# Softmax attention on one Trainium2 chip: part of the row sums moved from TensorE to accumulating DMAs

## Chip, cores and metric

The kernel runs as one program on the 8 cores of a Trainium2 chip. Every core works on its own share, and the time is the device time of the slowest core, in microseconds (us). Times of the kernel before come from three runs and from one profiled execution.

## What is computed

The reference is a two-layer network. In layer 0 the attention block is the part that matters here; `x` has 2 images of 256 channels on 48 x 48 positions, so there are N = 2304 keys and 8 heads of 32 channels:

```python
qkv = jnp.einsum('oc,bchw->bohw', w_qkv, x).reshape(B, h, 3 * d, N)
q, k, v = jnp.split(qkv, 3, axis=2)
...
attn = jax.nn.softmax(jnp.einsum('bhdk,bhdq->bhkq', k, q) * SCALE, axis=-2)
out = jnp.einsum('bhdk,bhkq->bhdq', v, attn).reshape(B, C, H, W)
out = out + lepe
```

The softmax runs over the keys. Besides the product of values and probabilities, every query needs the sum of its 2304 unnormalised probabilities, by which the product is divided. `lepe` is a 3 x 3 depthwise convolution of `v`. After it come a projection, a mixture of experts, and a second layer of the same build with window sums in place of the softmax; nothing of these changes.

## The kernel before

The change lies in `softmax_attention` (line 607 on), the stage that fills some 540 us of the span. A core works through 18 **units**. A unit is 256 queries (`QB`) of 4 heads (`QUAD`); 9 units share the keys of one group of heads. A unit is cut into 18 **steps** `kt` of 128 keys (`KT`). For step `i` the engines do this:

- TensorE, `scores(i)` (L803): 16 matmuls give a tile of scores, 128 keys by 4 x 256, in one of two PSUM buffers `s_ps`. It waits until the exponential of step `i - 2` is done (`weighed`).
- ScalarE (L930): the exponential of the tile, into one of six slots (`PROBS`) of the ring `prob` in SBUF.
- TensorE, `values(i)` (L815): the 4 heads' value products, added up in `acc_ps` over the 18 steps.
- The sum over the keys. In twelve steps (0 to 11) GpSimd adds two neighbouring tiles (L1040) into `prob2`, and TensorE adds the pair up with a matrix of ones four steps after the pair's first tile (`pair_sums`, L839). In steps 12 to 17 TensorE does it directly for each tile (`sum_products`, L822). That makes 6 + 6 sums a unit, each of 4 matmuls that the profile records as 8.

TensorE's order is written out by hand. Its iteration `i` is `scores(i + 2)`, then the first of its own **items**, then pair sums that are due, the second item, `values(i)`, and a third item if there is one. Items (`item`, L784) are scores for the next unit that VectorE reduces to the row maxima (L957); there are 41 a unit.

ScalarE's queue holds, between the exponentials, in nearly every unit: `take` at step 1, which copies the finished sums out of PSUM (L868); products of the 3 x 3 convolution at steps 2, 4, 13 and 15 (L919); in units 1 to 16 a piece of the preparation of expert weights at each of steps 5 to 12 (`split`, L878 to L883: eight pieces in odd units, four in even ones); and in four places longer copies (`set_rows`, L894).

GpSimd's queue holds, besides the pairs: additions of those convolution products (`add_product`, L1013), the division of the unit before (`divide`, L1018), and four `remainder`s of the expert weights (L1024). SyncE's queue loads queries, and once the remainders are done it stores 1 MB of prepared weights and loads the next 1 MB (`raw`), which `split` waits for.

A slot of `prob` is free for the exponential six steps later, once its value product is done and, if it belongs to a pair, the pair is added.

`x_cm` is the block's input, two tiles of 128 x 2304 in SBUF. The stage before reads it, `softmax_attention` doesn't, and the projection behind it adds to it.

Of the kernel before, what the change touches and what calls it, by code (L numbers as in the profile page):

```python
# [10 lines left out]
ALU = mybir.AluOpType  # L11
ACT = mybir.ActivationFunctionType
# [3 lines left out]
P = 128  # L16
# [3 lines left out]
CT = C // P  # L20
HEADS, HD = 8, 32
# [581 lines left out]
    return min(UNITS * ITEMS, ITEMS + ahead * ITEMS // KT)  # L603


def softmax_attention(core, qk_dram, v_dram, v_cm, w_tap, b_tap, out_cm, ident, row_valid_dram, experts_in, w_dram, x_sorted, share_dram):

# [8 lines left out]
    w1, w2, ln_g = experts_in  # L616
    PROBS = 6
    PACK = 8
    PAIR_STEPS = (0, 2, 4, 6, 8, 10)
    PAIR_DELAY = 4  # L620
    PAIRED = len(PAIR_STEPS)
# [10 lines left out]
    with ExitStack() as ctx:  # L632
# [2 lines left out]
        vs = [core.sb(ctx, "vs", [P, KT, P]) for _ in range(GROUPS)]  # L635
        ones = core.sb(ctx, "ones", [P, HD])
        prob = core.sb(ctx, "prob", [P, PROBS, QUAD, QB])
        prob2 = core.sb(ctx, "prob2", [P, 2, QUAD, QB])
        taken_sb = core.sb(ctx, "taken_sb", [P, 2, 2 * QB])
        packed = core.sb(ctx, "packed", [QUAD * PACK, 2, QB // PACK])  # L640
# [22 lines left out]
        ks_in = [[core.sem("ks_in") for _ in range(QUAD)] for _ in range(GROUPS)]  # L663
        vs_in = [core.sem("vs_in") for _ in range(GROUPS)]
        rows_set, turned, last_inverted, shares_out = (core.sem(n) for n in ("rows_set", "turned", "last_inverted", "shares_out"))
        block = ctx.enter_context(core.block())

        def pairs_before(step):

            unit, kt = divmod(step, KT)  # L670
            return unit * PAIRED + sum(first <= kt for first in PAIR_STEPS)

        @block.sync
        def _(sp):
# [82 lines left out]
            sp.wait_ge(parts_stored, 16 * PREPARED)  # L757
            sp.wait_ge(zeros_stored, 16 * clear_runs)

        @block.tensor  # L760
        def _(pe):
# [45 lines left out]
            def values(i):  # L807
                unit, kt = divmod(i, KT)
                if kt == 0:

                    pe.wait_ge(taken, unit)
                pe.wait_ge(weighed, i + 1)
                def value_products():
                    for h in range(QUAD):
                        mm = pe.matmul(acc_ps[h * HD:(h + 1) * HD, 0:QB], vs[unit // Q_UNITS][:, kt, h * HD:(h + 1) * HD],  # L815
                                       prob[:, i % PROBS, h], start=kt == 0, stop=kt == KT - 1)
                    return mm

                def sum_products():

                    for h in range(QUAD):
                        mm = pe.matmul(acc_ps[h * HD:(h + 1) * HD, QB:2 * QB], ones[:], prob[:, i % PROBS, h], start=False, stop=False)  # L822
                    return mm

                if kt in PAIR_STEPS or kt - 1 in PAIR_STEPS:
                    mm = value_products()
                elif kt == 0:
                    value_products()
                    mm = sum_products()
# [5 lines left out]
            def pair_sums(unit, slot):  # L835
                pair = unit * PAIRED + slot
# [10 lines left out]
            for i in range(STEPS):  # L847
                if i + 2 < STEPS:
                    scores(i + 2)
                own = list(range(items_by(i - 1), items_by(i)))  # L850
                for n in own[0:1]:
                    item(n)
                late = i % KT - PAIR_DELAY
                if late in PAIR_STEPS:
                    pair_sums(i // KT, PAIR_STEPS.index(late))
# [137 lines left out]
        def _(pool):  # L993
# [40 lines left out]
            for pair in range(UNITS * PAIRED):  # L1034
                unit, slot = divmod(pair, PAIRED)
                i = unit * KT + PAIR_STEPS[slot]
# [3 lines left out]
                pool.tensor_tensor(prob2[:, pair % 2], prob[:, i % PROBS], prob[:, (i + 1) % PROBS], ALU.add).then_inc(paired, 1)  # L1040
                tile, unit_in = divmod(unit, Q_UNITS)
                made = (unit_in - 1) * len(TAP_STEPS) if unit_in else TAP_CHUNKS
                if slot in (1, 2) and TAP_PARTS <= made + slot - 1 < TAP_CHUNKS:
                    add_product(tile, made + slot - 1)
                if unit and slot == 4:
                    divide(unit - 1)
                if unit == Q_UNITS and slot == 5:
                    for quarter in range(4):
                        add_taps(0, quarter)
                if slot == 5 and 1 <= unit <= PREPARED:  # L1050
                    for quarter in range(4):
                        remainder(unit - 1, quarter)
                if slot == 5:
                    for n in (made + 2, made + 3):
                        if TAP_PARTS <= n < TAP_CHUNKS:
                            add_product(tile, n)
            for quarter in range(4):
                add_taps(CT - 1, quarter)

# [1069 lines left out]
def metaformer(nc, ins, out):  # L2129

    with ExitStack() as keep:
# [63 lines left out]
        with ExitStack() as ctx:  # L2195
            v_cm = core.sb(ctx, "v_cm", [P, CT, T])
            with ExitStack() as proj:
# [11 lines left out]
            softmax_attention(core, qk_dram, v_dram, v_cm, small["w_tap"], small["b_tap"], out_cm, ident, ins["row_valid"],  # L2209
                              (ins["L0_ffn_W1"], ins["L0_ffn_W2"], ins["L0_ffn_ln_g"]), w_dram, x_sorted, share_dram)  # L2210
            core.end_phase()
            project_out(core, x_cm, w_proj, small["b_proj"], CT, o_cm=out_cm[:].rearrange("p (k t) -> p k t", k=CT))
# [192 lines left out]
```

## Time and profile before

| what | us |
|---|---|
| three runs, median (lowest to highest) | 1512.97 (1510.77 to 1514.99) |
| profiled execution, span of its slowest core (core 1) | 1508.6 |
| spans of the eight cores | 1491.7 to 1508.6 |
| what lies around that span, against the median of the runs | 4.4 |
| softmax attention, first to last exponential on core 1 | 133.8 to 674.0 |
| one unit there without disturbance (476.3 to 505.3) | 29.0 |

The span runs from the first to the last instruction of the slowest core. A time of the profiled execution as a run would show it is its span plus what lies around it. "Busy" in the profile is the union of the recorded intervals of an engine; matmuls are pipelined and overlap in it, so their cadence has to be read from start times.

### The profile page before, as it was taken

The page shows a single profiled execution, that of the slowest core. Times are in us where ns is not written, and L with a number is a line of the kernel's source. Part 1 is how long each engine was busy: PE and PEld are TensorE (multiplying, and loading weights), DVE is VectorE, ACT ScalarE, POOL GpSimd, SP SyncE. Part 2 cuts the span into 40 slices and gives each one's busy share as a digit, 9 for nine tenths or more (in the row PEclk, how much of TensorE's full clock was granted, in tenths as well). Part 3 has the DMA queues.
Part 4 walks back from the last instruction along what each step waited for, and adds up shares of the span by engine and source line. Part 5 has one row for each costly group of instructions (what it writes and reads, how often), then busy time and mean ns, then how long its engine had stood idle before and what let it go on. Part 6 is the DMA issues. An engine that isn't in the chain of part 4 may idle for free. (4 is left out here: it accounts for less than half of the span.)

```text
span 1508.6 us, 48196 instructions; the slowest of 8 cores (1491.7 to 1508.6 us)
## 1 busy us (share of the span) xinstructions
PE 1245.5 (83%) x21159; PEld 957.1 (63%) x21159; DVE 883.0 (59%) x1587; ACT 809.5 (54%) x1333; POOL 773.4 (51%) x544
## 2 busy tenths in 40 slices
PE   5868999999999999996803999999538569698788
PEld 4533577867776776763503888888325368586566
DVE  3437877778787877813712454454136736455468
ACT  3312778788688888871412566666005626354134
POOL 3043479879787997973272000000634479950154
PEclk9976999999999999997755999999768879899779
DMA  3369122322322223101546677874213652621030
GB/s 116 96 160 258 40 67 91 106 68 71 93 82 91 70 90 106 65 36 38 190 159 227 217 277 262 285 280 159 85 52 92 191 125 64 136 61 31 1 98 31
DMA packets 96658, 179.83 MB, mean 119 GB/s; under 512 B 12880, under 2 KB 79584, under 8 KB 90816
## 3 DMA queue, kind: packets, MB, share of 16 engines
q1 hardware_dynamic: 89248, 112.78, 25.3%
q0 software_dynamic: 7200, 63.97, 12.2%
q8 instruction: 166, 2.72, 0.8%
q14 instruction: 44, 0.36, 0.1%
HBM read 130.60 MB, written 46.01 MB: 117 GB/s over the span
## 5 line engine op out<-in xcount | busy, mean ns | idle before, releaser
L957 DVE TENSOR_REDUCE part_max<-m_ps 128x1 f32<-128x512 f32 (+1 forms) x720 | 417.8, 632 | 121.4 <-PE m_ps L784 119.2
L930 ACT ACTIVATE prob<-s_ps 128x1024 f32<-128x1024 f32 x324 | 330.7, 1026 | 103.8 <-PE s_ps L803 102.6
L1040 POOL TENSOR_TENSOR prob<-prob 128x1024 f32<-128x1024 f32 x108 | 256.5, 2380 | 123.9 <-ACT prob L930 99.8
L784 PE MATMUL m_ps<-ks,qs 96*32 96x512 f16 (+1 forms) x2880 | 274.5, 375 | 14.9 <-DMA ks<-qk_scratch 12.1
L803 PE MATMUL s_ps<-qs,ks 128*32 128x256 f16 x5184 | 226.4, 276 | 17.7 <-ACT prob L930 9.0
L815 PE MATMUL acc_ps<-prob,vs 128*32 128x256 f32 x2592 | 223.5, 383 | 0.5 <-ACT taken_sb L868 0.3
L803 PEld LDWEIGHTS s_ps<-qs,ks 128*32 128x32 f16 x5184 | 170.1, 97 | 67.4 <-ACT prob L930 13.8
L784 PEld LDWEIGHTS m_ps<-ks,qs 96*32 96x32 f16 x2880 | 106.0, 98 | 55.5 <-DVE part_max L957 25.5
L1818 ACT ACTIVATE h<-h_ps,tile_bias 128x256 f32<-128x256 f32 (+1 forms) x208 | 88.0, 423 | 90.1 <-PE h_ps L155 60.9
L815 PEld LDWEIGHTS acc_ps<-prob,vs 128*32 128x32 f32 x2592 | 101.6, 111 | 47.3 <-ACT taken_sb L868 6.4
L1736 POOL DMA_INDIRECT w<-w_scratch,w_row x24 | 22.5, 939 | 210.6 <-PE y_ps L1797 203.7
L1851 DVE TENSOR_TENSOR hl<-h,hh 128x256 f16<-128x256 f32 (+1 forms) x208 | 78.9, 379 | 77.4 <-ACT hh L1824 77.4
L1330 DVE TENSOR_SCALAR kept<-s_ps 128x768 f32<-128x768 f32 x90 | 86.0, 957 | 61.0 <-PE s_ps L1229 61.0
L1300 ACT ACTIVATE kept<-s_ps 128x768 f32<-128x768 f32 x90 | 72.9, 811 | 90.1 <-PE s_ps L1229 90.1
L1229 PE MATMUL s_ps<-qs,ks 124*32 124x192 f16 x2880 | 107.7, 250 | 14.2 <-DMA ks<-in_penalties 7.9
L1244 PE MATMUL acc_ps<-kept,vs 128*32 128x192 f32 x1440 | 106.7, 334 | 4.7 <-issue 4.1
L1229 PEld LDWEIGHTS s_ps<-qs,ks 124*32 124x32 f16 x2880 | 87.9, 97 | 26.9 <-issue 15.9
L153 PE MATMUL h_ps<-x,w 128*128 128x256 f16 (+1 forms) x416 | 102.8, 260 | 1.6
L154 PE MATMUL h_ps<-x,w 128*128 128x256 f16 (+1 forms) x416 | 102.6, 260 | 0.0
L155 PE MATMUL h_ps<-x,w 128*128 128x256 f16 (+1 forms) x416 | 102.4, 259 | 0.0
L1795 PE MATMUL y_ps<-w,hh 128*128 128x256 f16 x344 | 93.8, 273 | 0.0
L1796 PE MATMUL y_ps<-w,hh 128*128 128x256 f16 x344 | 93.8, 273 | 0.0
(290 smaller groups left out, 2587.8 us busy)
## 6 DMA issues: line engine op xcount, KB each, us to landing
raw<-in_L_ffn_W SPq DMA_DIRECT2D x24, 1024.0 KB, 9.2
w_scratch<-parts SPq DMA_DIRECT2D x16, 1024.0 KB, 5.1
ks<-in_penalties SPq DMA_DIRECT2D x12, 504.0 KB
ks<-qk_scratch SPq DMA_DIRECT2D x9, 576.0 KB, 9.5
v_scratch<-v_tok SPq DMA_DIRECT2D x12, 384.0 KB, 2.5
rows<-x_sorted SPq DMA_DIRECT2D x17, 256.0 KB
y_sorted<-y SPq DMA_DIRECT2D x17, 256.0 KB, 4.7
w_in<-in_L_ffn_w SPq DMA_DIRECT2D x16, 256.0 KB, 3.0
```

The source lines that it names most:

```text
L153: pe.matmul(out, w_hi, x_hi, start=first, stop=False)
L154: pe.matmul(out, w_hi, x_lo, start=False, stop=False)
L155: return pe.matmul(out, w_lo, x_hi, start=False, stop=last)
L784: mm = pe.matmul(m_ps[quarter * HD:(quarter + 1) * HD, n % BANKS, 0:size], qs[unit % Q_RING][0:3 * HD, h, first:first + HD], ks[unit // Q_ ...
L803: mm = pe.matmul(s_ps[i % 2][quarter * HD:(quarter + 1) * HD, h], ks[unit // Q_UNITS][:, h, first:first + HD], qs[unit % Q_RING][:, h], st ...
L815: mm = pe.matmul(acc_ps[h * HD:(h + 1) * HD, 0:QB], vs[unit // Q_UNITS][:, kt, h * HD:(h + 1) * HD], prob[:, i % PROBS, h], start=kt == 0, ...
L930: act.activation(prob[:, i % PROBS], s_ps[i % 2][:], ACT.Exp, scale=SCALE).then_inc(weighed, 1)
L957: dve.tensor_reduce(part_max[:, b, h * Q_TILES + tile, run:run + 1], m_ps[:, n % BANKS, 0:KEY_RUNS[run][1]], AX.X, ALU.max).then_inc(item_ ...
L1040: pool.tensor_tensor(prob2[:, pair % 2], prob[:, i % PROBS], prob[:, (i + 1) % PROBS], ALU.add).then_inc(paired, 1)
L1229: mm = pe.matmul(out.rearrange("p (b t) -> p b t", b=OWN_ROWS // BAND), ks[p % 2][:, h, key:key + CELL], queries_of(qs[g][:, h], block), s ...
L1244: mm = pe.matmul(acc_ps[h * HD:(h + 1) * HD, p % 2, 0:QUERIES], vs[g][:, row * CELLS + col, h * HD:(h + 1) * HD], kept[:, n % KEPT, h], st ...
L1795: pe.matmul(out, hh[:, b, m, tok], w2(j % W_RING, 0, m), start=m == 0, stop=False)
```

## The change

Units 0 to 16 form their sums in another way; unit 17 keeps the old one.

- Tiles of steps 0 to 3 are written by ScalarE not into `prob` but into four blocks of 128 x 1024, the **chains**, which lie in the space of `x_cm`. Tiles of steps 4 to 11 go into `prob`, and for each of them GpSimd issues a DMA that adds the tile (512 KB) to chain `kt % 4` (`add_to_chain`). So each chain gets two additions; the second waits until the first has landed.
- TensorE adds each chain up with the ones once (`chain_sums`) in iterations 13 to 16, after that chain's second DMA has landed.
- Tiles 12 and 13, and 14 and 15, are added in pairs on GpSimd; both pairs are summed on TensorE in iteration 17. Tiles 16 and 17 are summed directly. That is 4 + 2 + 2 sums a unit in place of 12.
- The slots of `prob` go round over 14 tiles a unit. A slot that held a chained tile is free only after its DMA has landed too. Steps 0 to 3 of the next unit wait until their chain has been summed.
- On GpSimd, the convolution's additions, the division and the remainders are put between DMAs and pairs in another order.
- After the last chained unit SyncE loads `x_cm` again from the input (2 DMAs of 1152 KB); the stage's end waits for it.

```diff
-    PAIR_STEPS = (0, 2, 4, 6, 8, 10)
+    CHAINS, CHAIN_TILES = 4, 12
+    CHAIN_SUM_FROM = 13
+    CHAINED_UNITS = UNITS - 1
+    PAIRS, LAST_PAIRS = (12, 14), (0, 2, 4, 6, 8, 10)
     PAIR_DELAY = 4
...
+        ring_place = [None if chained(i) and i % KT < CHAINS else i - CHAINS * min(CHAINED_UNITS, i // KT + 1) for i in range(STEPS)]
+        ring_steps = [i for i in range(STEPS) if ring_place[i] is not None]
...
+        def wait_freed(engine, i):
+
+            if ring_place[i] is None:
+                if i >= KT:
+                    engine.wait_ge(chain_summed, i // KT * CHAINS - CHAINS + i % KT + 1)
+                return
+            if ring_place[i] < PROBS:
+                return
+            before = ring_steps[ring_place[i] - PROBS]
+            unit, kt = divmod(before, KT)
+            engine.wait_ge(valued, before + 1)
+            if chained(before):
+                engine.wait_ge(chain_added[kt % CHAINS], 16 * (unit * (CHAIN_TILES // CHAINS - 1) + kt // CHAINS))
+            first = kt - kt % 2
+            if first in pair_steps(unit):
+                engine.wait_ge(paired, pair_number(unit, first) + 1)
...
+            sp.wait_ge(chain_summed, CHAINS * CHAINED_UNITS)
+            for k in range(CT):
+                sp.dma_start(x_cm[:, k], x_dram[0, k * P:(k + 1) * P, :]).then_inc(x_back, 16)
...
-                if kt in PAIR_STEPS or kt - 1 in PAIR_STEPS:
+                if chained(i) or kt - kt % 2 in pair_steps(unit):
                     mm = value_products()
...
+            def chain_sums(unit, x):
+                pe.wait_ge(chain_added[x], 16 * (unit + 1) * (CHAIN_TILES // CHAINS - 1))
+                for h in range(QUAD):
+                    mm = pe.matmul(acc_ps[h * HD:(h + 1) * HD, QB:2 * QB], ones[:], chain[:, x, h], start=False, stop=False)
+                mm.then_inc(chain_summed, 1)
...
+                if unit < CHAINED_UNITS and CHAIN_SUM_FROM <= kt < CHAIN_SUM_FROM + CHAINS:
+                    chain_sums(unit, kt - CHAIN_SUM_FROM)
+                elif kt - PAIR_DELAY in pair_steps(unit):
+                    pair_sums(unit, kt - PAIR_DELAY)
...
+                if unit < CHAINED_UNITS and kt == KT - 1:
+                    for first in PAIRS:
+                        pair_sums(unit, first)
...
-                if i >= PROBS:
-
-                    act.wait_ge(valued, i - PROBS + 1)
-                    act.wait_ge(paired, pairs_before(i - PROBS))
-                act.activation(prob[:, i % PROBS], s_ps[i % 2][:], ACT.Exp, scale=SCALE).then_inc(weighed, 1)
+                wait_freed(act, i)
+                act.activation(prob_of(i), s_ps[i % 2][:], ACT.Exp, scale=SCALE).then_inc(weighed, 1)
...
+            def add_to_chain(i):
+
+                unit, kt = divmod(i, KT)
+                x, turn = kt % CHAINS, kt // CHAINS
+                pool.wait_ge(weighed, i + 1)
+                if turn == 1:
+                    pool.wait_ge(valued, i - CHAINS + 1)
+                else:
+                    pool.wait_ge(chain_added[x], 16 * (unit * (CHAIN_TILES // CHAINS - 1) + turn - 1))
+                pool.dma_start(chain[:, x].rearrange("p h q -> p (h q)"), prob_of(i).rearrange("p h q -> p (h q)"),
+                               accum_op=ALU.add).then_inc(chain_added[x], 16)
```

The order of work on TensorE moves as follows, at the end of a unit (iterations 14 and 15, with the halves of their neighbours). In the rows `L839` is a pair's sum, `L822` a direct one, `L815` the value products, `L803` scores, `L784` and `L774` items. Before:

```order
L803 MATMUL s_ps<-qs,ks 32x256 x16
L784 MATMUL m_ps<-ks,qs 32x512 x4
L839 MATMUL acc_ps<-prob_121,ones 32x256 x4
L784 MATMUL m_ps<-ks,qs 32x512 x4
L822 MATMUL acc_ps<-prob,ones 32x256 x4
L815 MATMUL acc_ps<-prob,vs 32x256 x4
L784 MATMUL m_ps<-ks,qs 32x512 x4
L803 MATMUL s_ps<-qs,ks 32x256 x16
L784 MATMUL m_ps<-ks,qs 32x256 x4
L784 MATMUL m_ps<-ks,qs 32x512 x4
L822 MATMUL acc_ps<-prob,ones 32x256 x4
L815 MATMUL acc_ps<-prob,vs 32x256 x4
```

In the changed kernel, iterations 16 and 17 of a unit; there `L873` is a chain's sum, `L880` two pairs' sums in a row, `L860` a direct one, `L853` values, `L841` scores and `L822` items:

```order
L841 MATMUL s_ps<-qs,ks 32x256 x16
L822 MATMUL m_ps<-ks,qs 32x512 x4
L873 MATMUL acc_ps<-x_cm,ones 32x256 x4
L822 MATMUL m_ps<-ks,qs 32x512 x4
L860 MATMUL acc_ps<-prob,ones 32x256 x4
L853 MATMUL acc_ps<-prob,vs 32x256 x4
L841 MATMUL s_ps<-qs,ks 32x256 x16
L822 MATMUL m_ps<-ks,qs 32x512 x4
L822 MATMUL m_ps<-ks,qs 32x256 x4
L880 MATMUL acc_ps<-prob_121,ones 32x256 x8
L860 MATMUL acc_ps<-prob,ones 32x256 x4
L853 MATMUL acc_ps<-prob,vs 32x256 x4
```

The sums that stood in iterations 4, 6, 8 and 10 are gone, and iterations 13 to 17 hold eight where they held six.

GpSimd's queue of one unit with convolution work, before (`L1040` a pair, `L1013` a convolution addition, `L1018` the division, `L1024` a remainder):

```order
L1040 TENSOR_TENSOR prob_121<-prob 128x1024 x2
L1013 TENSOR_TENSOR tap_sum<-tap_sum,product 128x16x47
L1040 TENSOR_TENSOR prob_121<-prob 128x1024
L1013 TENSOR_TENSOR tap_sum<-tap_sum,product 128x16x47
L1040 TENSOR_TENSOR prob_121<-prob 128x1024 x2
L1018 TENSOR_TENSOR out_cm<-taken_sb,shares 128x256
L1040 TENSOR_TENSOR prob_121<-prob 128x1024
L1024 TENSOR_TENSOR parts<-raw,parts 128x512 x4
L1013 TENSOR_TENSOR tap_sum<-tap_sum,product 128x16x47 x2
```

And in the changed kernel (`L1086` the accumulating DMA, `L1056`, `L1061`, `L1067`, `L1094` in the roles of L1013, L1018, L1024 and L1040):

```order
L1086 DMA x_cm<-prob 128x1024 x2
L1056 TENSOR_TENSOR tap_sum<-tap_sum,product 128x16x47
L1086 DMA x_cm<-prob 128x1024 x2
L1056 TENSOR_TENSOR tap_sum<-tap_sum,product 128x16x47
L1086 DMA x_cm<-prob 128x1024 x2
L1061 TENSOR_TENSOR out_cm<-taken_sb,shares 128x256
L1086 DMA x_cm<-prob 128x1024 x2
L1067 TENSOR_TENSOR parts<-raw,parts 128x512 x2
L1094 TENSOR_TENSOR prob_121<-prob 128x1024
L1067 TENSOR_TENSOR parts<-raw,parts 128x512 x2
L1094 TENSOR_TENSOR prob_121<-prob 128x1024
L1056 TENSOR_TENSOR tap_sum<-tap_sum,product 128x16x47 x2
```

Four pairs have gone, eight DMAs have come, and the last pair now stands behind all of them and behind the four remainders.

## Rows read from the trace of the kernel before

**Rows 1.** The page: busy time by engine, and the span in 40 slices.
```profile
PE 1245.5 (83%) x21159; PEld 957.1 (63%) x21159; DVE 883.0 (59%) x1587; ACT 809.5 (54%) x1333; POOL 773.4 (51%) x544
...
PE   5868999999999999996803999999538569698788
...
PEclk9976999999999999997755999999768879899779
DMA  3369122322322223101546677874213652621030
```

**Rows 2.** Windows: one undisturbed unit; busy PE, PEld, DVE, ACT, POOL, granted clock, DMA share, GB/s.
```profile
476.30:505.30 29.00, 29.00 (x695) 21.07 (x691) 23.92 (x43) 25.41 (x32) 25.12 (x15) 1.00 0.23 77
```

**Rows 3.** Timeline of TensorE, iteration 14 of a unit: start, length, instructions.
```profile
381.35 0.78 PE L839 MATMUL acc_ps<-prob,ones 128*32 128x256 f32 x8
...
382.00 0.78 PE L822 MATMUL acc_ps<-prob,ones 128*32 128x256 f32 x8
382.43 0.78 PE L815 MATMUL acc_ps<-prob,vs 128*32 128x256 f32 x8
...
383.08 0.68 PE L803 MATMUL s_ps<-qs,ks 128*32 128x256 f16 x15
```

**Rows 4.** Timeline of ScalarE in that undisturbed unit: steps 0, 3 and 4, 5, 9, 12, and the next unit's 0.
```profile
476.29 1.02 ACT L930 ACTIVATE prob<-s_ps 128x1024 f32<-128x1024 f32 x1 [0.60 <-PE s_ps L803]
...
481.46 2.00 ACT L930 ACTIVATE prob<-s_ps 128x1024 f32<-128x1024 f32 x2
...
484.17 1.01 ACT L930 ACTIVATE prob<-s_ps 128x1024 f32<-128x1024 f32 x1
...
490.23 1.05 ACT L930 ACTIVATE prob<-s_ps 128x1024 f32<-128x1024 f32 x1
...
494.50 1.07 ACT L930 ACTIVATE prob<-s_ps 128x1024 f32<-128x1024 f32 x1
...
505.28 1.02 ACT L930 ACTIVATE prob<-s_ps 128x1024 f32<-128x1024 f32 x1 [0.61 <-PE s_ps L803]
```

**Rows 5.** Timeline of GpSimd in the same unit.
```profile
484.89 1.81 POOL L1013 TENSOR_TENSOR tap_sum<-tap_sum,product 128x752 f32<-128x752 f32 x1
...
490.78 4.74 POOL L1040 TENSOR_TENSOR prob<-prob 128x1024 f32<-128x1024 f32 x2
495.49 0.72 POOL L1018 TENSOR_TENSOR out_cm<-taken_sb,shares 128x256 f32<-128x256 f32 x1
...
498.52 4.51 POOL L1024 TENSOR_TENSOR parts<-raw,parts 128x512 f16<-128x512 f32 x4
```

**Rows 6.** Timeline of GpSimd behind this stage: DMAs that it issues one after another.
```profile
1081.15 0.95 POOL L2068 DMA_INDIRECT picked<-y_sorted,slot  x1 [0.27 <-issue]
1082.37 0.95 POOL L2068 DMA_INDIRECT picked<-y_sorted,slot  x1 [0.27 <-issue]
```

**Rows 7.** The DMA view, issues over the whole span: KB each, median us to landing.
```profile
raw<-in_L_ffn_W SPq DMA_DIRECT2D x24, 1024.0 KB, 9.2
...
x_cm<-in_x SPq DMA_DIRECT2D x2, 1152.0 KB, 7.7
...
shares<-share_scratch SPq DMA_DIRECT2D x68, 32.0 KB, 1.8
```

**Rows 8.** Windows: the stage of the experts; an end of a weight load; a stall; columns as in rows 2.
```profile
960.00:990.00 30.00, 29.79 (x305) 26.80 (x304) 14.93 (x33) 19.39 (x54) 2.81 (x3) 1.00 0.81 276
509.00:511.00 2.00, 2.00 (x49) 1.18 (x47) 2.00 (x4) 2.00 (x3) 1.50 (x1) 1.00 1.12 339
511.00:513.00 2.00, 0.80 (x24) 0.58 (x23) 0.69 (x2) 0.66 (x2) 1.45 (x1) 1.00 0.14 25
208.00:212.00 4.00, 2.46 (x32) 2.11 (x35) 1.29 (x2) 1.83 (x2) 2.88 (x2) 0.60 0.08 18
```

**Rows 9.** Waits in the stage (133.8 to 676): us in total, times, longest.
```profile
PEld s_ps L803 <- issue: 9.1, 11, 3.2
...
ACT prob L930 <- POOL prob L1040: 0.6, 2, 0.3
```

More of the change, by code:

```diff
@@ L637, in softmax_attention @@
         prob = core.sb(ctx, "prob", [P, PROBS, QUAD, QB])
+        chain = x_cm[:].rearrange("p k t -> p (k t)")[:, 0:CHAINS * QUAD * QB].rearrange("p (x h q) -> p x h q", x=CHAINS, h=QUAD)
         prob2 = core.sb(ctx, "prob2", [P, 2, QUAD, QB])
@@ L665, in softmax_attention, with chained, pair_steps, pair_number @@
         rows_set, turned, last_inverted, shares_out = (core.sem(n) for n in ("rows_set", "turned", "last_inverted", "shares_out"))
+        chain_added = [nc.alloc_semaphore(name=f"chain_added{x}") for x in range(CHAINS)]
+        chain_summed, x_back = core.sem("chain_summed"), core.sem("x_back")
         block = ctx.enter_context(core.block())
-        def pairs_before(step):
-            unit, kt = divmod(step, KT)
-            return unit * PAIRED + sum(first <= kt for first in PAIR_STEPS)
+        def chained(i):
+            unit, kt = divmod(i, KT)
+            return unit < CHAINED_UNITS and kt < CHAIN_TILES
+        def pair_steps(unit):
+            return PAIRS if unit < CHAINED_UNITS else LAST_PAIRS
+        def pair_number(unit, first):
+            return unit * len(PAIRS) + pair_steps(unit).index(first)
+        ring_place = [None if chained(i) and i % KT < CHAINS else i - CHAINS * min(CHAINED_UNITS, i // KT + 1) for i in range(STEPS)]
+        ring_steps = [i for i in range(STEPS) if ring_place[i] is not None]
+        def prob_of(i):
+            return chain[:, i % KT] if ring_place[i] is None else prob[:, ring_place[i] % PROBS]
+        def wait_freed(engine, i):
[13 more added lines that the diff above has]
+                engine.wait_ge(paired, pair_number(unit, first) + 1)
         @block.sync
@@ L821, in sum_products @@
                     for h in range(QUAD):
-                        mm = pe.matmul(acc_ps[h * HD:(h + 1) * HD, QB:2 * QB], ones[:], prob[:, i % PROBS, h], start=False, stop=False)
+                        mm = pe.matmul(acc_ps[h * HD:(h + 1) * HD, QB:2 * QB], ones[:], prob_of(i)[:, h], start=False, stop=False)
                     return mm
-                if kt in PAIR_STEPS or kt - 1 in PAIR_STEPS:
+                if chained(i) or kt - kt % 2 in pair_steps(unit):
                     mm = value_products()
-                elif kt == 0:
-                    value_products()
-                    mm = sum_products()
                 else:
@@ L833, in values, with pair_sums @@
                 mm.then_inc(valued, 1)
-            def pair_sums(unit, slot):
-                pair = unit * PAIRED + slot
+            def chain_sums(unit, x):
[3 more added lines that the diff above has]
+                mm.then_inc(chain_summed, 1)
+            def pair_sums(unit, first):
+                pair = pair_number(unit, first)
                 pe.wait_ge(paired, pair + 1)
@@ L1033, in _, with add_pair @@
             pool.memset(zero[:], 0.0).then_inc(zero_set, 1)
-            for pair in range(UNITS * PAIRED):
-                unit, slot = divmod(pair, PAIRED)
-                i = unit * KT + PAIR_STEPS[slot]
+            def add_to_chain(i):
+                unit, kt = divmod(i, KT)
+                x, turn = kt % CHAINS, kt // CHAINS
[6 more added lines that the diff above has]
+                               accum_op=ALU.add).then_inc(chain_added[x], 16)
+            def add_pair(unit, first):
+                i, pair = unit * KT + first, pair_number(unit, first)
                 pool.wait_ge(weighed, i + 2)
@@ L1039, in _ @@
                     pool.wait_ge(summed, pair - 1)
-                pool.tensor_tensor(prob2[:, pair % 2], prob[:, i % PROBS], prob[:, (i + 1) % PROBS], ALU.add).then_inc(paired, 1)
-                tile, unit_in = divmod(unit, Q_UNITS)
[L1042 to L1056, printed above, removed]
+                pool.tensor_tensor(prob2[:, pair % 2], prob_of(i), prob_of(i + 1), ALU.add).then_inc(paired, 1)
@@ new lines, in remainders, with products @@
+            def remainders(unit, quarters):
+                if 1 <= unit <= PREPARED:
+                    for quarter in quarters:
+                        remainder(unit - 1, quarter)
+            def products(unit, numbers):
+                tile, unit_in = divmod(unit, Q_UNITS)
+                for n in numbers:
+                    at = (unit_in - 1) * len(TAP_STEPS) + n
+                    if unit_in and TAP_PARTS <= at < TAP_CHUNKS:
+                        add_product(tile, at)
+            for unit in range(CHAINED_UNITS):
+                for kt in range(CHAINS, CHAIN_TILES):
+                    add_to_chain(unit * KT + kt)
+                    if kt in (CHAINS + 1, CHAINS + 3):
+                        products(unit, [(kt - CHAINS) // 2])
+                    if unit and kt == 9:
+                        divide(unit - 1)
+                remainders(unit, (0, 1))
+                add_pair(unit, PAIRS[0])
+                remainders(unit, (2, 3))
+                if unit == Q_UNITS:
+                    add_taps(0, 0)
+                    add_taps(0, 1)
+                add_pair(unit, PAIRS[1])
+                products(unit, (2, 3))
+                if unit == Q_UNITS:
+                    add_taps(0, 2)
+                    add_taps(0, 3)
@@ L1057, in _ @@
+            for slot, first in enumerate(LAST_PAIRS):
+                add_pair(CHAINED_UNITS, first)
+                if slot in (1, 2):
+                    products(CHAINED_UNITS, [slot - 1])
+                if slot == 4:
+                    divide(CHAINED_UNITS - 1)
+            products(CHAINED_UNITS, (2, 3))
             for quarter in range(4):
```

12 lines of the change are left out of this document (5 added, 7 removed).

## Prediction

> **What bounds the kernel now.** The page first [rows 1]: over the span no engine is full, but in the slices of softmax attention TensorE stands at nine tenths at the full granted clock, and the DMA engines at one to three tenths. A window over one undisturbed unit [rows 2] has TensorE busy in all of its 29.00 us, ScalarE 25.4 and GpSimd 25.1. Busy time of pipelined matmuls overlaps, so the cadence comes from the timeline of TensorE [rows 3]: a pair's sum starts at 381.35, the direct sum behind one item at 382.00, the value products at 382.43, with one more item the scores at 383.08. So a block of sums, values or scores takes 0.43 us and an item some 0.22, with no hole between them. A unit of 18 scores, 18 values and 12 sums is then 48 x 0.435 = 20.9 us, and its 41 items, some shorter, are the other 8.1. TensorE streams through and is the bound; what is removed there counts in full, until another engine or a transfer is late.
>
> In the waits of the stage [rows 9] TensorE's weight loads lost 9.1 us to "issue", in stretches where its queue had nothing to wait for, and ScalarE waited 0.6 us in all for GpSimd: pairs are no limit today.
>
> **The change on TensorE.** Units 0 to 16 lose 4 sums of 12: 4 x 0.435 = 1.74 us each, 29.6 us in 17 units. A unit would take 27.3.
>
> **ScalarE takes a part back.** The four sums that go stood in iterations 4 to 10; the end of the unit gets two more. I set the clock to zero where the exponential of step 4 ends, 481.46 + 2.00 = 483.46 [rows 4]. In this unit, an odd one with eight pieces of weight preparation, step 12's exponential ends at 495.57, 12.1 us later. TensorE needed 8 x 1.31 + 4 x 0.435 = 12.2 for the same steps, and will need 10.5 (a step without a sum is (27.3 - 8 x 0.435) / 18 = 1.32). ScalarE is then 1.6 us behind. Two score buffers give TensorE a lead of 2 x 1.31 less 0.6 for scores and 1.03 for the exponential, about 0.9. So each of 8 odd units gives back some 0.75, together 6 us. Even units have four pieces and are covered.
>
> **GpSimd's queue.** It loses four pairs (4.74 us for two [rows 5], so 2.37 each) and gains eight DMA issues. No row has a plain DMA from GpSimd. The nearest are its indirect ones [rows 6]: 0.95 busy, and 1.22 from start to start. I take c = 1.1 per issue, between 0.95 (the gap hides behind neighbours) and 1.22. What counts is not the queue's sum but its last pair, tiles 14 and 15, for which TensorE waits in iteration 17. From zero the queue runs 8 issues, 2 convolution additions of 1.8, the division of 0.7, remainders of 4.5 and two pairs of 2.37 [rows 5]: 8c + 13.5, which is 22.3 with c = 1.1. TensorE reaches that place at 12.1 + 1.31 (iteration 12) + 3 x 1.75 + 2.18 (13 to 16, with their sums) + 1.1 = 21.9, in even units at 21.3. So 0.4 to 1.0 late, 0.75 on average, in the 12 units (2 to 7 and 11 to 16) that have both additions there: 9 us. In the other five the queue is 3.6 us shorter and on time. Queued behind the pair are two convolution additions, 3.6 us, over before the next zero. At c = 0.95 the term is 0; at c = 1.22 it is 1.8 x 12 = 21 us. Moving the remainders back makes the weight load of the next unit later: they end at 8c + 11.2 = 20, store and load take some 8 us (503 to 511 [rows 5, 8]), and the next unit's first piece is due at 29. I count nothing, with only 1 us left.
>
> **The transfers.** 8 x 512 KB a unit. The first can start at 1.2 (its issue), and I take the fixed part of a landing from the 32 KB transfers, 1.8 us [rows 7]. If one occupies the DMA engines for t, the eighth lands at 3.0 + 8t. It is needed at 19.3 (chain 3's sum in iteration 16) and at 19.8 (its slot, for step 17's exponential). The low bound of t is the rate of a plain stream: 276 GB/s at a share of 0.81, and 339 with the engines full [rows 8], so 340 GB/s and 1.54 us. The high bound is twice that, 3.08, for the destination is read as well. I take 1.9, nearer to the plain rows: those streams go through HBM with all cores pulling, this one stays in SBUF. Then the eighth lands at 18.2, in time, and second turns, 4 steps behind the first, are not held up. The term is zero up to t = 2.04. With the 23% that other queues use [rows 2] the DMA engines would be some 75% full.
>
> The Trainium skill ("DMA: Bandwidth & Descriptors", section "Where 436 GB/s comes from") puts the ceiling between SBUF and the DMA engines at 435 GB/s. If both reads share it, t is estimated at 2.4 and the sum would be about 1544; no row here has such a transfer, so this stands beside the sum.
>
> **TensorE's program.** In 509 to 511 the DMA engines are full (share 1.12), and in 511 to 513 TensorE is busy only 0.80 of 2.00 us [rows 8], in one of the stalls booked as "issue" [rows 9]. It looks as if instructions come late when the queues are full. The DMA engines will be busy about three times as long. I take 4 us more; the ends are 0 and 19 (three times 9.1, less what is there).
>
> **Small things at nothing.** ScalarE gets no instruction more. SyncE reloads x_cm beside unit 17, which takes 20 us; a load of that size lands in 7.7 us [rows 7] and is issued behind step 4. Without that cover it would cost up to 10 us once. Unit 17 is unchanged, VectorE untouched.
>
> **Sum.** -29.6 + 6 + 9 + 0 + 4 = -10.6. On the profiled execution 1508.6 becomes 1498.0; 4.4 us lie around it against the median of 1512.97, so **1502**. The forecast's own range is 1488 (no issue or instruction cost, part of ScalarE's) to 1508.
>
> **Rival 1: the accumulating transfers are too slow, slower than before.** The place is the landing of the eighth DMA, before iterations 16 and 17. For it speaks that the destination is read as well as the source and that the DMAs come faster than one in two steps; against it, that the DMA engines are idle three quarters of a unit now. It decides from t = 2.2 on: there the eighth lands 1.2 late, which with ScalarE's part eats the 1.74. At 2.4 it lands at 22.2, 2.9 late: 17 x (2.9 - 1.74 + 0.35) = +26, and with 4 for the program about 1543. At 3.08 it lands at 27.6, 8.3 late: 17 x 6.9 = +117, about 1634. Such stalls may cost more: behind a long stall the granted clock was 0.60 for 4 us (208 to 212 [rows 8]), mostly its lower level of 1.2 GHz, and TensorE did about 1 us less of work there than at full clock. A rule of the Trainium skill speaks for this rival ("Collectives: The Full Stack", section "The bandwidth ceiling: the fold count and why AG ≠ RS ≠ AR"): a transfer that adds needs two source reads per write and so runs at half of a copy's rate. By that rule the time is that of t = 3.08. 36%, of it 20 above 1560 or near it.
>
> **Rival 2: GpSimd's queue takes the place of TensorE's sums.** An issue costs 1.22 or more also between other instructions. Zero to zero is then 8c + 13.5 + 6.1 (from the last pair's sum: itself, direct sum, values, scores, two steps, the wait for `take` and an exponential) = 29.4, against 29.0 now. Sum -29.6 + 6 + 21 + 4 = +1.4, about 1514; above c = 1.17 such units gain nothing. For it: the rows of the indirect DMAs are exactly that long. Against: they also fetch indices. 14%.
>
> **Rival 3: the program comes late.** All of the 19 us, 1517. For it: six of the long "issue" stalls lie in or right behind a weight load; against: the new transfers leave HBM alone. 6%.
>
> That the change doesn't do what it says is excluded by the order of the instructions: the sums are gone from TensorE and the DMAs stand in GpSimd's queue.
>
> **How the numbers follow.** Forecast 44%, rivals 36, 14 and 6. 0.3% is 4.5 us, about what a measurement here tells from no change: 1508.4 to 1517.5. The forecast lies below but for 3 points, of rival 2 three points fall below; rival 1 gives 2 points to the middle and 34 above, rival 3 half to the middle. So faster 0.44, same 0.16, slower 0.40. The range goes from 1488 to 1560: it leaves out 4 points below and about 16 of rival 1 above.
>
> **What would show it.** Right: undisturbed units of 27.3 to 28.4 us, no wait of ScalarE for a DMA, waits of TensorE for GpSimd's last pair under 1 us a unit, landings of the accumulating DMAs 5 us after issue or less. Rival 1: DMA share near 1 from step 5 to 17, ScalarE or TensorE waiting for a DMA on x_cm for more than 2 us in every unit, and units over 30 us. Rival 2: GpSimd without idle time and TensorE waiting for prob2 in the 12 units, not in the others. Rival 3: "issue" well over 20 us. The forecast is wrong if t is over 2.04, if c is over 1.17, or if units without convolution work don't get shorter.

## The result, and the profile after

The changed kernel takes 1623.46 us in the median of 4 runs (1618.11 to 1672.4), the kernel before beside it 1513.98. The ratio is **1.069**, 95% interval 1.060 to 1.078: 7% slower, where 1502 was forecast. Its profiled execution has a span of 1616.3 us. In some executions, the one of 1672.4 among them, the cores of one half of the chip run longer, whatever the kernel; ratios, and single times called undisturbed, leave these out.

Most readings below go by the **stage**: first to last exponential of softmax attention, median of the eight cores. Before it is 537.0 us, now 647.1. The 110 us more are all of the loss; what follows the stage takes 826 and 824.

The page, busy time and slices of the span, as [rows 1]:

```profile
PE 1262.0 (78%) x20615; PEld 899.4 (56%) x20615; DVE 882.4 (55%) x1587; ACT 810.0 (50%) x1333; POOL 730.8 (45%) x612
...
PE   4967888888887878887683099999945749889788
...
PEclk8968999999999999999876599999966779999869
DMA  3379788888886988986153648878422364351021
```

The roles have been exchanged: in the stage TensorE is at seven or eight tenths, and the DMA engines, at one to three before, at six to nine. Windows of the whole stage, of its least disturbed unit, and of a stall with the stretch behind it (columns as in [rows 2]; more in [rows 8]):

```profile
133.00:780.00 647.00, 539.96 (x11682) 331.40 (x11674) 405.43 (x732) 432.94 (x523) 387.43 (x317) 0.96 0.82 183
684.30:717.50 33.20, 29.05 (x666) 17.33 (x661) 23.84 (x44) 25.68 (x33) 22.13 (x19) 1.00 0.84 181
...
268.00:272.00 4.00, 2.38 (x28) 1.26 (x32) 1.12 (x2) 1.35 (x2) 1.58 (x3) 0.72 0.53 104
272.00:276.00 4.00, 3.09 (x64) 1.92 (x56) 2.37 (x4) 1.50 (x2) 4.00 (x4) 0.86 0.94 178
```

The best unit is 33.2 us against 29.0, with every engine idle for a part of it. What they wait for is in the waits of the stage (133 to 800), as [rows 9]:

```profile
ACT prob L973 <- DMA x_cm<-prob: 153.3, 95, 5.9
...
POOL out_cm L1061 <- DMA shares<-share_scratch: 115.1, 16, 10.0
PEld acc_ps L873 <- DMA x_cm<-prob: 69.8, 56, 4.4
...
PE acc_ps L873 <- DMA x_cm<-prob: 50.7, 50, 4.1
...
PEld s_ps L841 <- issue: 21.0, 44, 2.4
...
PEld acc_ps L853 <- issue: 12.9, 32, 2.5
...
PEld acc_ps L880 <- POOL prob L1094: 11.5, 9, 3.5
```

ScalarE waits 95 times for an adding DMA to free a slot, 153.3 us in all, and TensorE 56 times for a chain. The second row wasn't foreseen: GpSimd stands in the division, waiting for the quotients `shares`, in 16 of the units. The timeline of ScalarE in the best unit, steps 12 to 17, shows the rate at which slots come free (compare [rows 4]):

```profile
703.35 1.02 ACT L973 ACTIVATE prob<-s_ps 128x1024 f32<-128x1024 f32 x1 [0.35 <-DMA x_cm<-prob]
...
706.09 1.02 ACT L973 ACTIVATE prob<-s_ps 128x1024 f32<-128x1024 f32 x1 [1.20 <-DMA x_cm<-prob]
...
708.68 1.02 ACT L973 ACTIVATE prob<-s_ps 128x1024 f32<-128x1024 f32 x1 [0.74 <-DMA x_cm<-prob]
...
711.53 1.02 ACT L973 ACTIVATE prob<-s_ps 128x1024 f32<-128x1024 f32 x1 [1.82 <-DMA x_cm<-prob]
...
714.02 1.02 ACT L973 ACTIVATE prob<-s_ps 128x1024 f32<-128x1024 f32 x1 [0.64 <-DMA x_cm<-prob]
...
716.54 1.02 ACT L973 ACTIVATE prob<-s_ps 128x1024 f32<-128x1024 f32 x1 [1.50 <-DMA x_cm<-prob]
```

Each starts when a DMA lands, 2.5 to 2.9 us apart, where TensorE alone could go on every 1.3 to 1.75. The DMA view of the stage (133 to 780): queues with packets, MB and share of 16 engines, then issues, as [rows 7]:

```profile
q0 software_dynamic: 19584, 71.31, 58.3%
q1 hardware_dynamic: 28943, 45.73, 22.8%
...
x_cm<-prob POOLq DMA_DIRECT2D x136, 512.0 KB, 7.6
...
shares<-share_scratch SPq DMA_DIRECT2D x68, 32.0 KB, 6.9
```

q0 holds the adding DMAs alone. 58.3% of 647 us over 136 of them is **2.77 us** of all 16 engines each, close to the 2.5 between landings in a row (over all units and cores such landings are 2.6 apart in the median). And the `shares`, 32 KB, land in 6.9 us instead of 1.8. Last, the timeline of GpSimd in another unit (compare [rows 5]):

```profile
261.39 0.86 POOL L1086 DMA_DIRECT2D x_cm<-prob  x1 [0.49 <-ACT prob L973]
270.42 0.72 POOL L1061 TENSOR_TENSOR out_cm<-taken_sb,shares 128x256 f32<-128x256 f32 x1 [8.16 <-DMA shares<-share_scratch]
271.09 1.75 POOL L1086 DMA_DIRECT2D x_cm<-prob  x2
272.23 2.91 POOL L1067 TENSOR_TENSOR parts<-raw,parts 128x512 f16<-128x512 f32 x2
```

The seventh and eighth DMA are queued behind the division, idle 8.16 us, and are issued 9.7 us behind the sixth. So the late small transfer makes the large ones late too.

### The profile page after: what moved, and what is told of

The parts are those of the page before. It is cut to its first block and busy times, and to the rows that moved or that the text cites. A ratio compares the mean times of both kernels' runs of the same rounds, so it can differ in the third digit from the quotient of the medians.

```text
span 1616.3 us, 47244 instructions; the slowest of 8 cores (1599.4 to 1616.3 us)
## 1 busy us (share of the span) xinstructions
PE 1262.0 (78%) x20615; PEld 899.4 (56%) x20615; DVE 882.4 (55%) x1587; ACT 810.0 (50%) x1333; POOL 730.8 (45%) x612
## 5 line engine op out<-in xcount | busy, mean ns | idle before, releaser
L973 ACT ACTIVATE prob<-s_ps 128x1024 f32<-128x1024 f32 x256 | 261.2, 1027 | 174.8 <-DMA x_cm<-prob 153.3
L822 PE MATMUL m_ps<-ks,qs 96*32 96x512 f16 (+1 forms) x2880 | 258.2, 379 | 18.6 <-DMA ks<-qk_scratch 11.5
L841 PE MATMUL s_ps<-qs,ks 128*32 128x256 f16 x5184 | 216.1, 281 | 39.8 <-ACT prob L973 26.6
L841 PEld LDWEIGHTS s_ps<-qs,ks 128*32 128x32 f16 x5184 | 144.9, 99 | 124.6 <-ACT prob L973 56.8
L1086 POOL DMA_DIRECT2D x_cm<-prob x136 | 130.4, 1052 | 152.8 <-ACT prob L973 130.3
L853 PE MATMUL acc_ps<-prob,vs 128*32 128x256 f32 x2048 | 170.2, 391 | 2.6 <-issue 2.4
L822 PEld LDWEIGHTS m_ps<-ks,qs 96*32 96x32 f16 x2880 | 87.7, 99 | 71.1 <-DVE part_max L1000 35.8
L1094 POOL TENSOR_TENSOR prob<-prob 128x1024 f32<-128x1024 f32 x40 | 114.0, 2854 | 2.9 <-ACT prob L973 2.9
L1056 POOL TENSOR_TENSOR tap_sum<-tap_sum,product 128x752 f32<-128x752 f32 (+1 forms) x48 | 107.5, 2366 | 0.0
L853 PEld LDWEIGHTS acc_ps<-prob,vs 128*32 128x32 f32 x2048 | 71.1, 113 | 42.9 <-issue 8.9
```

The costliest lines, as they stand in the source:

```text
L822: mm = pe.matmul(m_ps[quarter * HD:(quarter + 1) * HD, n % BANKS, 0:size], qs[unit % Q_RING][0:3 * HD, h, first:first + HD], ks[unit // Q_ ...
L841: mm = pe.matmul(s_ps[i % 2][quarter * HD:(quarter + 1) * HD, h], ks[unit // Q_UNITS][:, h, first:first + HD], qs[unit % Q_RING][:, h], st ...
L973: act.activation(prob_of(i), s_ps[i % 2][:], ACT.Exp, scale=SCALE).then_inc(weighed, 1)
L1056: pool.tensor_tensor(sums, sums, product[:, at % 2, :, x0:x1], ALU.add).then_inc(tap_step, 1)
L1086: pool.dma_start(chain[:, x].rearrange("p h q -> p (h q)"), prob_of(i).rearrange("p h q -> p (h q)"), accum_op=ALU.add).then_inc(chain_add ...
L1094: pool.tensor_tensor(prob2[:, pair % 2], prob_of(i), prob_of(i + 1), ALU.add).then_inc(paired, 1)
```

## Experiments

The theories: **T**, the bytes of the adding DMAs, which occupy the engines some 2.5 us each, and that would be twice a copy's time; **Q**, the order of GpSimd's queue; **I**, the number of issues on GpSimd or of waits, whatever the bytes.

**1. A copy in place of the addition.**

```diff
-                pool.dma_start(chain[:, x].rearrange("p h q -> p (h q)"), prob_of(i).rearrange("p h q -> p (h q)"),
-                               accum_op=ALU.add).then_inc(chain_added[x], 16)
+                pool.dma_start(chain[:, x].rearrange("p h q -> p (h q)"), prob_of(i).rearrange("p h q -> p (h q)")).then_inc(chain_added[x], 16)
```

> The eight DMAs of a unit copy the tile into the chain in place of adding it (the sums, and so the output, leave out the overwritten tiles); bytes written, issues, waits and order as in the change. In the changed kernel queued landings are 2.5 us apart. Theory A (the adding DMA is slow because it reads destination and source, twice the bytes): landings 1.25 to 1.55 us apart, hardly a wait of ScalarE for these DMAs, units near 28 us, time 1495 to 1515. Theory B (a DMA of 512 KB from GpSimd is slow whatever it does, by its descriptors or its queue): still 2.5 us apart and 1610 to 1635.

Stage 553.2 us, ratio 1.016 (1.007 to 1.025). Its DMA view:

```profile
q0 software_dynamic: 19584, 71.31, 32.6%
...
x_cm<-prob POOLq DMA_DIRECT2D x136, 512.0 KB, 4.3
...
shares<-share_scratch SPq DMA_DIRECT2D x68, 32.0 KB, 3.2
```

32.6% of 557 us is 1.34 us a DMA for the same packets and bytes, so an addition costs 2.07 times a copy. Copies that land in a row are 1.4 us apart in the median. Without the addition 94 of the 110 us are gone, and ScalarE waits 22.4 us for slots in place of 153.3. The undisturbed runs, 1527 to 1537 us, still lie above the 1515 that theory A allowed. 16 us of the stage stay: GpSimd waits 64.8 us for `shares`, and TensorE 32.9 for its last pair.

**2 and 3. Half the bytes, and hardly any.** The same eight DMAs on 512 and on 16 of the 1024 columns; the edit of run 3 is shown.

```diff
-                pool.dma_start(chain[:, x].rearrange("p h q -> p (h q)"), prob_of(i).rearrange("p h q -> p (h q)"),
+                pool.dma_start(chain[:, x].rearrange("p h q -> p (h q)")[:, 0:16], prob_of(i).rearrange("p h q -> p (h q)")[:, 0:16],
```

> The eight DMAs still add, but only 512 of the 1024 columns (the sums leave out the added tiles of two heads). Theory A and any theory by bytes: landings 1.25 to 1.4 us apart, time as the copy's, 1495 to 1515. Theory B by a fixed cost per DMA or per descriptor: still about 2.5 us apart and over 1600.

> The eight DMAs add only 16 of 1024 columns (the sums leave out nearly all of the added tiles): issues, waits and order as in the change, next to no bytes. It prices what is left without the transfers. Theory of the prediction (1.74 us a unit less on TensorE, part given back by ScalarE and by GpSimd's last pair): units of 27.5 to 28.5, 1493 to 1508. Rival 2 (GpSimd's queue takes the place of the sums): waits of TensorE for the pairs of 1.5 us and more in the 12 units with convolution work, 1508 to 1520. It also shows whether GpSimd's additions, 2.85 us beside the DMAs against 2.38 before, get slower by the descriptors (then here too) or by the bytes (then not here).

Half: stage 542.0; two undisturbed runs of 1512.06 and 1514.81 us, too few for an interval. q0 takes 38.3% of 547 us, 1.54 a DMA. 16 columns: stage 521.3, ratio 0.994 (0.991 to 0.996). Its queue, and two of its units in windows, an even and an odd one:

```profile
q0 software_dynamic: 19584, 1.12, 6.2%
```

```profile
493.01:520.62 27.61, 27.61 (x665) 17.82 (x660) 23.60 (x43) 23.10 (x27) 23.67 (x20) 1.00 0.38 94
520.62:548.70 28.08, 28.08 (x663) 17.48 (x659) 23.60 (x43) 25.21 (x31) 24.55 (x21) 1.00 0.35 92
```

With all issues, waits, sums and packets (19584) in place but without the bytes, the stage is 15.7 us shorter than before the change, so I falls: what costs is bytes. The ratio shows less of that gain, because on the two slowest cores what follows the stage takes 849 and 851 us, 826 and 823 before; nothing here says why. 0.25 us a DMA with 16 columns, 1.54 with 512 and 2.77 with all fit a fixed 0.25 and 2.5 per 512 KB.

**4 and 5. The division behind the eighth DMA** (the edit shown); in 5 the pair of tiles 14 and 15 also ahead of the last two remainders.

```diff
-                    if unit and kt == 9:
+                    if unit and kt == CHAIN_TILES - 1:
```

> Only the place of the division on GpSimd's queue moves: behind the last of the unit's eight DMAs instead of behind the sixth. Theory C (two parts: some 70 us from the transfers themselves, the rest because the division waits up to 10 us for its shares, which land late behind the full DMA queues, and holds back the last two DMAs): seventh and eighth landing 2.5 us apart from the sixth, units of 33 to 34 us in place of 35 to 37, time 1575 to 1595. Rival D (the transfers alone set the pace, the held-back DMAs would have queued anyway): 1610 to 1625.

> All eight full DMAs, the division behind them as in the run before, and the last pair moved ahead of the last two remainders. If what remained above 33 us a unit there (5 to 9 us at step 1 in some units) is TensorE waiting in iteration 17 for GpSimd's last pair: those steps fall to 2.6 us, stage 605 to 618, time 1580 to 1592. If the transfers alone hold it: 1593 to 1603, as there.

Run 4: stage 626.0, two undisturbed runs of 1597.09 and 1602.39 us, above the 1595 of theory C and below the 1610 of rival D. GpSimd's wait for `shares` goes from 115.1 to 40.0 us, and 21 us are gone: Q is real and the smaller part. GpSimd now stands at the fifth to eighth DMA instead, which wait for the first additions to their chains (79.4 us). Run 5: ratio 1.057 (1.048 to 1.066), stage 630.7. TensorE's wait for the last pair falls from 25.3 to 0.6 us, and still there is no gain on run 4: the remainders end later, the 1 MB load behind them too, and ScalarE waits for it 15.1 and 11.4 us.

**6 and 7. Fewer DMAs, more pairs.** Four DMAs with pairs 8 to 14, six with pairs 10 to 14; the last two remainders behind the last pair. Of the edit of run 6:

```diff
-    CHAINS, CHAIN_TILES = 4, 12
...
+    CHAINS, CHAIN_TILES = 4, 8
...
-    PAIRS, LAST_PAIRS = (12, 14), (0, 2, 4, 6, 8, 10)
+    PAIRS, LAST_PAIRS = (8, 10, 12, 14), (0, 2, 4, 6, 8, 10)
```

> A smaller dose that should pay: only tiles 4 to 7 are added to chains (four DMAs a unit), tiles 8 to 15 in four pairs on GpSimd; 4 + 4 + 2 = 10 sums a unit on TensorE, the chains' in iterations 9, 10, 11 and 13; the division stands behind the first pair and the last pair ahead of the last two remainders. Theory (2.5 us of the DMA engines for each adding DMA, nothing else new): four occupy 10 us of a unit of 28, the fourth lands about when its slot is needed, hardly a wait. Units of 28.1 (ScalarE's pace) to 28.5, stage 10 to 16 us shorter than before (537), time 0.7 to 1.1% under before, at 2% not told from it. Rival: small transfers and TensorE's program still come late beside the four, or GpSimd's queue does: within 0.3% of before or above.

> Six DMAs a unit (tiles 4 to 9, two chains get two additions, two get one), pairs 10, 12 and 14, 4 + 3 + 2 = 9 sums on TensorE. Theory by 2.5 us each: 15 us of the DMA engines besides 7 for the other queues, 22 of 28; the sixth lands 17.5 us after step 4's exponential, 1 us after its slot is due: stage 0 to 12 us shorter than before, time 0 to 0.8% under it. Rival (queueing is worse than the sum, as with eight): 1 to 3% above before.

Four: ratio 1.045 (1.039 to 1.051), stage 605.3. Six: 1.059 (1.052 to 1.067), 618.1. Both are longer than even their rivals allowed. The waits of the stage with four name a cause that the forecast did not have:

```profile
ACT parts L932 <- DMA raw<-in_L_ffn_W: 30.8, 7, 7.9
ACT raw L927 <- DMA raw<-in_L_ffn_W: 16.2, 6, 3.9
```

The remainders at the end of the queue make the weight load late, where the prediction had seen that only 1 us was left. In run 7 the granted clock differs as well: four cores had 0.87 to 0.89 in the stage and took 619 to 638 us for it, the other four 0.95 to 0.97 and 610 to 617. These two runs mix several costs, hence the next.

**8, 9 and 10. Four, six and eight DMAs in one order:** DMAs, then pairs 8 and 10 where there are any, four remainders, pairs 12 and 14, the division last. Of the edit of run 8:

```diff
...
+                add_pair(unit, 8)
+                add_pair(unit, 10)
+                remainders(unit, (0, 1, 2, 3))
+                add_pair(unit, 12)
+                add_pair(unit, 14)
+                if unit:
+                    divide(unit - 1)
...
```

> Four DMAs a unit as in e5_four, but GpSimd's queue in another order: pairs 8 and 10, the four remainders, pairs 12 and 14, and the division last. In e5_four the division waited up to 5.3 us for its shares, the remainders ended at step 3 of the next unit, and ScalarE then waited up to 9 us at step 5 for the weights. Theory E (that queue order is what cost e5_four its time; four times 2.5 us of transfers fit): no wait of ScalarE for raw over 1 us, undisturbed units of 28.1 to 29, stage 518 to 535, time 0 to 1% under before. Rival (the transfers also slow the loads themselves, whatever the order): raw still waited for in most units, stage over 560, time over 1.5% above before.

> Six DMAs a unit in the same order of GpSimd's queue. Theory E with 2.5 us per DMA: the sixth lands 17.5 us after step 4's exponential, 1 us late; units of 28.5 to 30, stage 530 to 550, time 0 to 1.5% above before. Rival as for four: over 590.

> All eight DMAs of the change, with the remainders ahead of both pairs and the division last: what eight transfers cost when no small transfer holds GpSimd's queue. By 2.5 us each the eighth lands 23 us after step 4's exponential, 3.7 us late: units of 31 to 33.5, stage 570 to 600, time 1545 to 1575. If it stays over 1590, the transfers also slow something else.

| DMAs a unit | sums a unit | stage | ratio (95%) | ScalarE waits for a DMA's slot |
|---|---|---|---|---|
| 0 (before) | 12 | 537.0 | 1 | none |
| 4 | 10 | 552.9 | 1.016 (1.010 to 1.022) | 42.1, 27 times |
| 6 | 9 | 588.8 | 1.039 (1.032 to 1.047) | 84.2, 63 times |
| 8 | 8 | 622.6 | 1.056 (1.050 to 1.063) | 132.2, 94 times |

Neither of the two other orders of the queue saves eight DMAs, and two more DMAs cost 36 and 34 us, although each time a sum is saved. All three were longer than expected: four and six by 18 and 39 us of stage, eight by 20 us of time, which takes it over the 1590 that it named as the sign that the transfers slow something else. A division that waits for `shares` is no longer the cause, since that wait is gone from all; the wait for slots is what grows. In run 10 two windows, each from the exponential of step 5 to that of step 17, and the queues in the first of them, show what sets its time:

```profile
464.11:489.12 25.01, 20.43 (x462) 11.87 (x458) 18.25 (x34) 16.13 (x20) 16.51 (x15) 1.00 1.01 205
606.50:631.34 24.84, 20.99 (x454) 12.62 (x450) 17.43 (x33) 17.75 (x24) 19.18 (x17) 0.93 1.02 213
```

```profile
q0 software_dynamic: 1152, 4.19, 88.8%
q1 hardware_dynamic: 345, 0.87, 11.0%
```

The DMA engines are full, a share of 0.99 to 1.06 in this stretch of all 17 units: the eight additions take 22.2 of the 25.0 us (8 x 2.77), the other queues the rest.

In the run with four the division and the weight load are on time, and its stage is 52 us shorter than in run 6, with the same DMAs.

**11 and 12. Two DMAs:** tiles 2 and 3 into two chains; pairs 4 to 12, 11 sums; or pairs 4 to 14, 10 sums.

```diff
-    CHAINS, CHAIN_TILES = 4, 12
+    CHAINS, CHAIN_TILES = 2, 4
```

> Edit: two chains of two tiles each, so only 2 adding DMAs a unit (tiles 2 and 3 into the chains of tiles 0 and 1), their sums in iterations 6 and 7; pairs 4, 6, 8, 10 and 12; 2 + 5 + 4 = 11 sums a unit against 12 of the kernel before; the division and the remainders behind pair 8 and pair 10. The whole result is computed. The theory (the bytes of adding DMAs, 2.5 us each, are what costs, by delaying the exponentials' slots and the small and 1 MB transfers beside them): two DMAs are over by step 7 and nobody waits for them; the unit loses one sum of 0.43 us, 17 times, 7 us; stage 530 to 537 us against 537, time 1503 to 1513 (ratio 0.993 to 1.0). The rival (any adding DMA costs beyond its landing, in proportion to bytes: eight gave +86 us in the ordered version of the stage, four +16): 2 would give +8 less 7, time 1510 to 1520.

> Edit: as in the run with 11 sums (2 adding DMAs a unit), and tiles 14 and 15 are a pair too: pairs 4 to 14, 2 + 6 + 2 = 10 sums a unit, pairs 12 and 14 summed in iteration 17. The whole result is computed. GpSimd has the six pairs of the kernel before and 2 issues more. The theory (only bytes cost): two sums fewer, 0.87 x 17 = 14.8 us, of which ScalarE takes some 3 back; stage 523 to 530, time 1499 to 1506. The rival (GpSimd's last pair is late: its queue is pairs 6 x 2.35, additions 4 x 1.8, division 0.7, remainders 4.5, issues 1.2, together 27.7 of the unit's 28.1, and the last pair can start only at step 15): TensorE waits for pair 14 in iteration 17 in the 12 units with convolution work; stage 537 to 550, time 1513 to 1525.

11 sums: stage 540.8, ratio 1.003 (0.998 to 1.007), no difference that this measurement can tell and no gain. The stage is above the 530 to 537 of the theory, although ScalarE waits for such a DMA only twice (4.3 us), and the undisturbed runs (1508 to 1521 us) fit the rival better: two DMAs still cost about what their one sum saves, and no run shows where. 10 sums: stage 562.1, ratio 1.014 (1.000 to 1.029), which leaves open whether the whole is slower. Its waits (133 to 680) show the rival's mechanism: GpSimd, with all six pairs and the issues, is late for iteration 17. The stage is longer than the rival's 550, so these waits need not be all of it.

```profile
PEld acc_ps L882 <- POOL prob L1097: 27.6, 21, 2.2
...
PE acc_ps L882 <- POOL prob L1097: 18.3, 15, 1.7
```

No version that does the whole computation beats the kernel before.

## Why the prediction was wrong, step by step

- **What bounds the kernel, and the terms of TensorE and ScalarE** held. Without the bytes (run 3) undisturbed units take 27.6 and 28.1 us, where the prediction had 27.3 for even units and 28.05 for odd ones. The stage there is 15.7 us shorter than before, where these two terms alone make 23.6; 4.7 of the difference are waits for the last pairs, and the rest was not traced.
- **The transfers are the step that failed.** It took t = 1.9, "nearer to the plain rows", between 1.54 and 3.08. Measured: 2.5 between landings, 2.77 of engine time, so the term, which it had at zero up to t = 2.04, was not zero. By its own numbers the DMA engines would have been 79% full (15.2 of 27.3 us, and 23%), not "some 75%"; it is 82% over the stage. The reasoning weighed two things, the rate of the plain streams and a second read, that of the destination, and let the first decide. A copy on this path takes 1.34, less than the low end, so the rows through HBM were a poor measure of SBUF to SBUF, and the doubling is real: the q0 rows of the change and of run 1 give 2.07. No run separates the second read from the addition itself as its reason. By the Trainium skill's rule ("Collectives: The Full Stack", section "The bandwidth ceiling: the fold count and why AG ≠ RS ≠ AR") a transfer that adds reads two sources and so runs at half of a copy's rate, which the page states for the adding step of a collective; here the trace agrees with it, by that 2.07.
- **The formula for the eighth landing** was right in kind: 3.0 + 8t is 23.0 with t = 2.5. In the best unit step 4's exponential ended at 691.8, and step 17's slot, the eighth DMA's, came free at 716.5: 24.7. That is 4.9 us after it was needed, and with -1.74 and +0.35 the unit would be 32.5; it is 33.2. 4.2 x 17 is 71 of the 110 us.
- **The rest, 39 us,** had no term: the division and its small transfer. "Who is queued behind a waiting instruction" was asked of the last pair only. The move of the division gives back 21 us (run 4). The other 18 are spread over units longer than the best. Over all units the place is plain: from the end of step 4's exponential to the start of step 17's it takes 20.8 us before, 27.0 after the change and 25.8 in run 10, while a mean unit goes from 30.4 to 36.7 and 35.4. In run 10, where nothing waits for `shares`, 85.6 of the 110 us stay, 5.0 a unit, and 4.9 of them are in that stretch. The formula's 23.0 has no term for the other queues, which run in the same stretch on engines that are full; this is read from the shares of run 10, and no run was made without the other transfers. What "issue" and the clock behind stalls add, no run separated.
- **GpSimd's queue.** c was taken as 1.1. The DMA at 271.09 with its neighbour is recorded as 1.75 for two, but the next instruction starts 1.14 after them: 0.57 an issue, below the low end of 0.95. The term of 9 us was too large (in run 3 the waits of TensorE for the last pairs are 4.7 us), and rival 2 was not the cause. That the queue does decide once it has six pairs is shown by run 12.
- **TensorE's program.** 4 us taken, ends 0 and 19. "Issue" ahead of scores grew from 9.1 to 21.0, ahead of values from 3.4 to 12.9, and without bytes it is 3.8 and 5.2: it comes with the traffic, as assumed, and the two together grew by 21, about the high end of 19. TensorE was waiting for DMAs in the same units, so it isn't added to the sum.
- **Remainders and weight load** at nothing: right for the change itself, whose waits have no row for `raw`; in runs 5 to 7, with the order changed, it was what came next.
- **Rival 1** was the mechanism, with its place and its signs: units of 33 us and more, 9 us of ScalarE's waits a unit, and a mean DMA share of 0.90 from step 5 to step 17. By its own sum it gives 17 x (3.7 - 1.74 + 0.35) + 4 = +43, about 1556 at t = 2.5, too little by the queue's part and by landings that don't follow each other without gaps. The 1634 that the rival had for t = 3.08 is near the measured 1623 by luck: t is smaller, and the queue and the other transfers make up the rest. The measured time lies outside of the range, whose upper end cut that rival in two. By the Trainium skill's page "DMA: Bandwidth & Descriptors", section "Where 436 GB/s comes from", t was estimated at 2.4, which the 2.5 bears out. The rival, with 36% in all and 20 near or above 1560, was given too small a chance.

## What to carry over

Price an accumulating DMA at twice the engine time of a copy within SBUF, and count it, with what the other queues move at that time, against the stretch in which it may run, not against the mean load of the DMA engines: 8 x 2.77 us a unit, 22 of 29, left no room between the first tile and the last sum. When large transfers are added, look for the smallest ones on the path (here 32 KB), and for what is queued behind the instruction that waits for them. A version with the bytes taken out, all issues and waits kept, tells in one run whether time goes to traffic or to instructions.

## What the hardware showed that was not expected

- An adding DMA of 512 KB within SBUF takes 2.07 times the engine time of a copy with the same 144 packets.
- A 32 KB load from DRAM lands in 6.9 us (median) beside these transfers, in 3.2 beside copies, in 2.9 beside half-width additions, in 1.9 beside those of 16 columns, and in 1.8 in the kernel before.
- GpSimd's records of additions behind an adding DMA are longer (2.9 us in place of 2.4), but the start-to-start times are the same 2.3, so it is the record that grows, not the work. With 16 columns they are as long (3.0 a pair), beside copies they are not (2.36): it goes with the adding DMAs and not with their bytes.
- Behind a stall of TensorE the granted clock was 0.72 over four us and 0.86 over the next four, between its levels of 1.2 and 2.4 GHz; over the stage the mean of the slowest core fell only from 0.98 to 0.96.
